# The message stage of a graph network: 13 groups of four tiles a row in place of four units

### What does this kernel compute?

```python
def _L3_gnn_ref(x, edge_index, edge_attr, W1, b1, W2, b2, W3, b3):
    src = edge_index[0]
    dst = edge_index[1]
    msg = jax.nn.relu(x[src] + edge_attr)
    aggr = jax.ops.segment_sum(msg, dst, num_segments=x.shape[0])
    h = (1.0 + EPS) * x + aggr
    h = jax.nn.relu(h @ W1.T + b1)
    h = jax.nn.relu(h @ W2.T + b2)
    return h @ W3.T + b3
```

### What was edited?

The stage works on 13 groups of four tiles a row instead of four units. There are two banks of 512 elements for the turned matrices (before, one pair used as a whole), three for the gathered rows, one accumulator for the whole row in place of one for each half, three buffers of turned matrices and of raw messages, and six of cut messages, all of them the stage's own. In its step b TensorE turns b, gathers b-1 and scatters b-5; ScalarE copies b and rectifies b-2; VectorE adds b, cuts b-1, and adds up the row once, three groups late. Edge features come in loads of 28 and 24 tiles. The scores and the attention stages keep their units. `done(row, b)` counts groups as `by_unit(row, u)` counts units.

```diff
@@ -1792,134 +1792,125 @@
 def message_first_phase(nc, k):
+    msg_of, msg_back = buffers(6)
+    (three, back3), (two, back2) = buffers(3), buffers(2)
     with Phase(nc, "message") as ph:
-        hot = [ph.sb(f"hot{b}", [P, 2, BT // 2, P, 2], BF16) for b in range(NB)]
-        sel_src = [ph.sb(f"sel_src{i}", [P, LONGEST, P], BF16) for i in range(2)]
-        edge = [ph.sb(f"edge{i}", [P, HALF, D], F32) for i in range(2)]
-        raw = [ph.sb(f"raw{i}", [P, LONGEST * D], F32) for i in range(2)]
-        room = 3 * LONGEST * D
-        msg = [ph.sb(f"msg{u}", [P, room], F32)[:] for u in range(2)] + \
-              [k.wide[:].rearrange("p c d -> p (c d)")[:, n * room:(n + 1) * room] for n in range(2)]
+        hot = [ph.sb(f"hot{i}", [P, 2, BT // 2, P, 2], BF16) for i in range(NB)]
+        sel_src = [ph.sb(f"sel_src{i}", [P, BT, P], BF16) for i in range(3)]
+        edge = [ph.sb(f"edge{i}", [P, b - a, D], F32) for i, (a, b) in enumerate(HALVES)]
+        raw = [ph.sb(f"raw{i}", [P, BT, D], F32) for i in range(3)]
+        msg = [ph.sb(f"msg{i}", [P, 3, BT, D], F32) for i in range(6)]
+        psT = [ph.ps(f"psT{i}", [P, BT * P], BF16) for i in range(2)]
+        psG = [ph.ps(f"psG{i}", [P, 512], F32) for i in range(3)]
+        acc = ph.ps("acc", [P, 512], F32)
+        turned, copied = ph.sem("turned"), ph.sem("copied", NB)
+        hot_in = [ph.sem(f"hot_in{b}") for b in range(NB)]
+        gathered, added, made = ph.sem("gathered", NB), ph.sem("added", NB), ph.sem("made", NB)
+        scattered, row_read = ph.sem("scattered", NB), ph.sem("row_read", 1)
+        rest_made, cut = ph.sem("rest_made"), ph.sem("cut", NB)
         thirds = ph.sb("thirds", [P, D], F32)
-        psT = ph.ps("psT", [P, 2 * 1024], BF16)
-        psG = [ph.ps(f"psG{i}", [P, 1024], F32) for i in range(2)]
-        acc = [ph.ps(f"acc{i}", [P, 512], F32) for i in range(2)]
-        turned, copied = ph.sem("turned"), ph.sem("copied", NU)
-        hot_in = [ph.sem(f"hot_in{b}") for b in range(NB)]
-        gathered, added, made = ph.sem("gathered", NU), ph.sem("added", NU), ph.sem("made", NU)
-        scattered, half_read = ph.sem("scattered", NU), ph.sem("half_read", 4)
-        rest_made, parted = ph.sem("rest_made"), ph.sem("parted", NU)
         here_in = [ph.sem(f"here_in{i}") for i in range(2)]
         ph.begin()
         rows = k.edge_rows.rearrange("(p t) d -> p t d", p=P)
-
-        def size(u):
-            return UNITS[u][1] - UNITS[u][0]
-
-        def part(u, m):
-
-            return msg[u][:, m * LONGEST * D:(m * LONGEST + size(u)) * D]
-
-        def unit_of_last(b):
-            return max(u for u, (first, end) in enumerate(UNITS) if first < (b + 1) * BT)
-
         with nc.Block() as block:
             @block.sync
             def _(eng):
                 with eng.Fori(0, CH) as row:
                     for b in range(NB):
-                        for half in range(2):
-                            if b == half * (HALF // BT):
-                                eng.wait_ge(added, by_unit(row, 2 * half + 1 - NU))
-                                eng.dma_start(edge[half][:], rows[:, bass.ds(row * SLOTS + half * HALF, HALF), :])\
-                                   .then_inc(here_in[half], 16)
-                        eng.wait_ge(scattered, by_unit(row, unit_of_last(b) - NU))
+                        for n, (first, end) in enumerate(HALVES):
+                            if b * BT == first:
+                                eng.wait_ge(added, done(row, end // BT - 1 - NB))
+                                eng.dma_start(edge[n][:], rows[:, bass.ds(row * SLOTS + first, end - first), :])\
+                                   .then_inc(here_in[n], 16)
+                        eng.wait_ge(scattered, done(row, b - NB))
                         eng.dma_start(hot[b][:].rearrange("p n q s m -> p (n q s m)"), kept_hots(k.kept_dst, row, b))\
                            .then_inc(hot_in[b], 16)
             @block.vector
             def _(eng):
-                def add(row, u):
-                    n, half = size(u), u // 2
-                    at = UNITS[u][0] - half * HALF
-                    eng.wait_ge(gathered, by_unit(row, u))
-                    eng.wait_ge(made, by_unit(row, u - 2))
-                    if u % 2 == 0:
+                def add(row, b):
+                    eng.wait_ge(gathered, done(row, b))
+
+                    eng.wait_ge(made, done(row, b - back3[b]))
+                    half = int(b * BT >= HALVES[0][1])
+                    first, last = (HALVES[half][n] for n in (0, 1))
+                    if b * BT == first:
                         eng.wait_ge(here_in[half], row * 16 + 16)
-                    eng.tensor_tensor(raw[u % 2][:, 0:n * D], psG[u % 2][:, 0:n * D], flat(edge[half][:, at:at + n, :]),
-                                      ALU.add).then_inc(added, 1)
-
-                def part_rests(row, u):
-
-                    eng.wait_ge(made, by_unit(row, u))
-                    eng.tensor_tensor(part(u, 1), part(u, 0), upper_halves(part(u, 0)), ALU.subtract)\
+                    s = b * BT - first
+                    eng.tensor_tensor(flat(raw[three[b]][:]), psG[three[b]][:, 0:BT * D],
+                                      flat(edge[half][:, s:s + BT, :]), ALU.add).then_inc(added, 1)
+
+                def part_rests(row, b):
+
+                    m = msg[msg_of[b]]
+                    high = m[:].rearrange("p n t d -> p (n t d)").bitcast(BF16)\
+                        .rearrange("p (n e two) -> p n e two", n=3, two=2)[:, :, :, 1]
+                    eng.wait_ge(made, done(row, b))
+                    eng.tensor_tensor(flat(m[:, 1, :, :]), flat(m[:, 0, :, :]), high[:, 0, :], ALU.subtract)\
                        .then_inc(rest_made, 1)
-                    eng.wait_ge(rest_made, row * NU + (u + 1))
-                    eng.tensor_tensor(upper_halves(part(u, 2)), part(u, 1), upper_halves(part(u, 1)), ALU.subtract)\
-                       .then_inc(parted, 1)
-
-                def add_half(row, u):
-                    if u % 2 == 1:
-                        half = u // 2
-                        eng.wait_ge(scattered, by_unit(row, u))
-                        eng.wait_ge(half_read, row * 4 + (2 * half + 4))
-                        eng.tensor_reduce(thirds[:], acc[half][:, 0:3 * D].rearrange("p (n c) -> p c n", n=3),
-                                          AX_X, ALU.add).then_inc(half_read, 1)
-                        eng.wait_ge(half_read, row * 4 + (2 * half + 5))
+                    eng.wait_ge(rest_made, row * NB + (b + 1))
+                    eng.tensor_tensor(high[:, 2, :], flat(m[:, 1, :, :]), high[:, 1, :], ALU.subtract)\
+                       .then_inc(cut, 1)
+
+                def add_row(row, b):
+                    if b == NB - 1:
+                        eng.wait_ge(scattered, done(row, b))
+                        eng.tensor_reduce(thirds[:], acc[:, 0:3 * D].rearrange("p (n c) -> p c n", n=3),
+                                          AX_X, ALU.add).then_inc(row_read, 1)
+                        eng.wait_ge(row_read, 2 * row + 2)
                         here = flat(k.sums[:, bass.ds(row, 1), 0:D])
-                        eng.tensor_tensor(here, here, thirds[:], ALU.add).then_inc(half_read, 1)
-
-                staged(eng, (0, add), (1, part_rests), (3, add_half), n=NU)
+                        eng.tensor_tensor(here, here, thirds[:], ALU.add).then_inc(row_read, 1)
+
+                staged(eng, (0, add), (1, part_rests), (3, add_row))
             @block.scalar
             def _(eng):
-                def copy(row, u):
-                    eng.wait_ge(turned, row * NU + (u + 1))
-                    eng.wait_ge(gathered, by_unit(row, u - 2))
-                    eng.copy(sel_src[u % 2][:, 0:size(u), :].rearrange("p t e -> p (t e)"), psT[:, 0:size(u) * P])\
-                       .then_inc(copied, 1)
-
-                def rectify(row, u):
-                    eng.wait_ge(added, by_unit(row, u))
-                    eng.wait_ge(scattered, by_unit(row, u - NU))
-                    eng.activation(part(u, 0), raw[u % 2][:, 0:size(u) * D], ACT.Relu).then_inc(made, 1)
-
-                staged(eng, (0, copy), (1, rectify), n=NU)
+                def copy(row, b):
+                    eng.wait_ge(turned, row * NB + (b + 1))
+                    eng.wait_ge(gathered, done(row, b - back3[b]))
+                    eng.copy(flat(sel_src[three[b]][:]), psT[two[b]][:]).then_inc(copied, 1)
+
+                def rectify(row, b):
+                    eng.wait_ge(added, done(row, b))
+                    eng.wait_ge(scattered, done(row, b - msg_back[b]))
+                    eng.activation(flat(msg[msg_of[b]][:, 0, :, :]), flat(raw[three[b]][:]), ACT.Relu).then_inc(made, 1)
+
+                staged(eng, (0, copy), (2, rectify))
             @block.tensor
             def _(eng):
-                def turn(row, u):
-                    eng.wait_ge(copied, by_unit(row, u - 1))
```

(48 more changed lines are left out.)

### Where does the old version spend its time?

The page is one execution under the profiler, slowest core; times in us unless marked ns, Lnnn a source line. Parts: engine busy times, 40 slices in busy tenths (PEclk is TensorE's granted clock), DMA queues, the critical chain, the costliest instruction groups (busy, mean ns, idle before and its releaser), DMA issues. The chain is left out here.

```text
span 6255.5 us, 221519 instructions
## 1 busy us (share of the span) xinstructions
PE 4205.9 (67%) x76964; PEld 3636.2 (58%) x77160; DVE 4737.7 (76%) x9087; ACT 2482.6 (40%) x8161; POOL 2198.6 (35%) x2033
## 2 busy tenths in 40 slices
PE   3566637996885888446676676677775566666666
PEld 3456536885884666335555555566664455555555
DVE  7999988997556999677888888799998444444444
ACT  0000005774884777246666666200000233333333
POOL 0355520001663777246666666444442000000000
PEclk6677768998998999767777777799998788888888
DMA  7600006995884666179999999899996555555553
GB/s 305 253 0 0 0 8 245 335 337 195 251 252 134 204 206 206 63 267 366 372 372 370 369 373 374 300 348 347 348 348 216 174 191 186 187 188 186 189 184 128
DMA packets 796470, 1466.54 MB, mean 234 GB/s; under 512 B 331790, under 2 KB 419358, under 8 KB 790096
## 3 DMA queue, kind: packets, MB, share of 16 engines
q1 hardware_dynamic: 744784, 1412.43, 64.2%
q0 software_dynamic: 51584, 52.90, 2.5%
HBM read 903.11 MB, written 561.90 MB: 234 GB/s over the span
## 5 line engine op out<-in xcount | busy, mean ns | idle before, releaser
L723 POOL DMA_INDIRECT edge_rows<-p_ranked_rows,p_ranked_index x686 | 795.3, 1159 | 458.4 <-DMA p_ranked_rows<-in_edge_attr 252.8
L937 ACT CAST p_conv_counts<-p_conv_psA 128x512 bf16<-128x512 f32 x1274 | 732.6, 586 | 240.0 <-PE p_conv_psA L958 198.7
L1850 DVE TENSOR_TENSOR p_message_raw<-p_message_psG,p_message_edge 128x896 f32<-128x896 f32 x196 | 200.8, 1025 | 683.5 <-PE p_message_psG L1906 683.5
L970 PE MATMUL p_conv_acc<-table,p_conv_counts 128*128 128x192 bf16 x5096 | 633.6, 246 | 57.1 <-DVE sums L917 57.1
L1880 ACT COPY p_message_sel_src<-p_message_psT 128x1792 bf16<-128x1792 bf16 x196 | 302.9, 1546 | 909.3 <-PE p_message_psT L1897 909.3
L1450 ACT ACTIVATE p_ranked_unused<-p_ranked_psR 128x128 bf16<-128x128 f32 x2548 | 663.2, 321 | 0.0
L131 DVE TENSOR_TENSOR p_conv_hot<-iota_twice,by_dst 128x512 bf16<-128x512 bf16 x1862 | 640.9, 417 | 8.4 <-PEq L104 4.5
L1450 ACT ACTIVATION_READ_ACCUMULATOR p_ranked_unused<-p_ranked_psR 128x1 f32 x2548 | 617.0, 254 | 0.0
L958 PE MATMUL p_conv_psA<-p_conv_hot 128*128 128x128 bf16 x5096 | 550.9, 219 | 41.0 <-DMA p_conv_hot<-kept_dst 26.8
L1473 PE MATMUL p_ranked_psQK<-qm,p_ranked_sel 128*128 (+1 forms) x7644 | 424.7, 184 | 130.5 <-DVE p_ranked_sel L1376 130.2
L723 POOL DMA_INDIRECT edge_rows<-p_attend_rows,p_attend_index x338 | 356.3, 1054 | 409.2 <-DMA p_attend_rows<-in_edge_attr 316.2
(11 more groups left out here) (308 smaller groups left out, 10262.5 us busy)
## 6 DMA issues: line engine op xcount, KB each, us to landing
kept_dst<-p_conv_hot SPq DMA_DIRECT2D x637, 256.0 KB, 2.4
p_message_hot<-kept_dst SPq DMA_DIRECT2D x637, 256.0 KB, 2.9
p_conv_hot<-kept_dst SPq DMA_DIRECT2D x343, 256.0 KB
hidden<-slot_rows SPq DMA_DIRECT2D x98, 896.0 KB
kept_sel<-p_ranked_sel SPq DMA_DIRECT2D x98, 896.0 KB
p_attend_sel<-kept_sel SPq DMA_DIRECT2D x98, 896.0 KB, 6.4
edge_rows<-sums SPq DMA_DIRECT2D x7, 11648.0 KB, 95.3
kept_src<-p_layer_hot SPq DMA_DIRECT2D x637, 128.0 KB
```

The lines of the kernel that those rows point to most:

```text
L723: eng.indirect_dma_start(k.edge_rows, bass.IndirectOffsetOnAxis(self.index[b][:, t:t + 1], 0), self.rows[b][:, t, :], None, bounds_check=k ...
L937: eng.copy(flat(counts[counts_of[b]][:]), psA[bank_of[b]][:]).then_inc(copied, 1)
L970: last = eng.matmul(acc[:, 0:3 * width].rearrange("p (a n c) -> p a n c", a=1, n=3), counts[counts_of[b]][:, j, :], table[:, inner, :, 0:w ...
L1850: eng.tensor_tensor(raw[u % 2][:, 0:n * D], psG[u % 2][:, 0:n * D], flat(edge[half][:, at:at + n, :]), ALU.add).then_inc(added, 1)
```

### How long did it take before?

| what | value |
|---|---|
| median of 3 runs | 6255.34 us (6251.61 to 6257.12) |
| profiled execution, its own time / span | 6257.23 us / 6255.5 us |
| busy in the span: PE, DVE, ACT, POOL | 4205.9, 4737.7, 2482.6, 2198.6 us |
| message stage, 4870 to 6212 us | 1342 us for 49 rows |
| busy in the stage: PE, PEld, DVE, ACT | 847.78, 772.69, 648.03, 459.28 us |
| granted clock, DMA share, GB/s in the stage | 0.81, 0.56, 186 |
| PE in the stage idle before the scatter, ended by DVE's last cut | 250.8 + 168.3 us, 195 times |
| PE in the stage idle before `turn`, ended by a load of one-hots | 137.3 us, of it 69.8 us once |
| ACT in the stage idle before its copy, ended by PE's `turn` | 909.3 us |

### What did the forecast say?

It took the gather-add-cut-scatter chain as the bound, then VectorE: 18.0 us a row plus 2.2 makes 20.2 against 27.3, saving 7.1 a row, 348 us in 49 rows. Forecast 5910 us, 8 times in 10 between 5800 and 6090.

### Did it help?

Run time went down by 8.0%.

| | before | after |
|---|---|---|
| median of 3 runs | 6255.34 us | 5757.19 us (5752.25 to 5758.96) |
| ratio | | 0.9203, 95% interval 0.9182 to 0.9224 |
| message stage, from 4870 us to its last scatter | 1344 us | 847 us |
| busy in it: PE / DVE / ACT | 849 / 648 / 459 us | 678 / 742 / 575 us |
| granted clock, DMA share, GB/s in it | 0.81, 0.56, 186 | 0.96, 0.84, 296 |

The change takes 498 us away, and 497 of them lie in the stage. A row of it falls from 27.2 to 17.1 us (first to last add of the stage: 4879.6 to 6206.5 us in the trace before, for 195 steps of a unit, four to a row; 4879.5 to 5714.6 us in the trace after, for 636 steps of a group, 13 to a row).

The account below looks back on a forecast made before the run.

Parts of the forecast that it names:

- The chain as the limit: Message stage: gather, add, cut and scatter of a unit run one after another, 27.28 us a row; the change removes this.
- The clock: TensorE in the message stage: at a granted clock of 0.81 its work is 17.3 us a row, 1.33 us a group.
- The fear itself: Message stage: TensorE held at 1.2 GHz, 28.0 us a row, 6290 us; gentler form 6095 us; slower given 0.09.
- The price of VectorE: VectorE in the message stage: passes of 0.42, 0.41, 0.51 us, 1.34 a group; with row sum 18.0 us a row.
- the supposed best case: Message stage: VectorE's 18.0 us a row alone sets the pace, giving 5800 us.
- The rest of a row: Message stage: 2.2 us a row added for imperfect overlap of VectorE and TensorE and for slow stretches.
- slow stretches: Scatters in the message stage: 12 matmuls take 2.10 us at 1.2 GHz, 1.21 at 2.4; part of the 2.2 us.
- DMA and ScalarE: Message stage: DMA, share 0.56, has room for 20 us a row (about 0.76); ScalarE needs less than VectorE.

### Why the change made the kernel faster, and why the prediction missed its size

The outcome first: 6255.34 us became 5757.19 us (ratio 0.9203), because TensorE no longer waits, unit by unit, for VectorE's cut of the messages. Before, the gather of one unit, its add, the cut of the unit ahead and that one's scatter ran one after another, 419 us of TensorE's idle time in the stage; and with those waits its granted clock was 0.81 on average, which stretched the gathers and scatters of that same chain. After, the scatter comes four groups behind its gather, the wait is gone, the clock is 0.96, and TensorE does the same work in 678 us instead of 849.

- **The chain as the limit: right, and shown.** The prediction said that gather, add, cut and scatter followed one another and that the change would take this chain apart. With the four units kept and only VectorE's order turned round, so that it cuts the last unit before it adds the next, the kernel took 5927.4 us: 326 of the 498 us by one line. With the 13 groups kept but the units' short lags and call order put back (scatter one group behind its gather instead of four, Relu one group behind its copy instead of two), it took 6741.7 us, 488 us slower than the kernel before in the same round. So small groups as such do not pay; what pays is the distance between the steps of the chain. That the size of a group matters by how much distance the buffers allow and how often a chain is paid is argued from this. One reading was loose: the four steps are not those of one unit. VectorE's program adds the unit just gathered before it cuts the unit ahead, and this order, not the data, tied the scatter to the gather; that is why swapping two calls gave so much.
- **The clock: part of the gain, though the prediction counted it only as a risk.** It kept TensorE at 0.81 in its sum, and feared that TensorE, never full, might be held at 1.2 GHz and the time end at 6290 us. Sixteen matmuls that nobody reads, put in front of each scatter of the kernel before, raised the clock from 0.81 to 0.99 and took 192 us away, with all the order of the work as it was. Some 300 of the 498 us did not come back by the clock alone. How the change's own gain divides between the two is not shown, since taking out the waits raises the clock as well. The fear itself came true in another kernel: groups with short lags ran the whole stage at 0.50. There TensorE waited 0.90 and 1.10 us for VectorE in two steps read from the timeline, 2.99 us apart. The Trainium skill's page "TensorE: Matmul & The Clock Gate", section "What's actually happening", says that the throttled clock is the default and activity releases it. The filler's 0.99 agrees; in the kernel at 0.50, TensorE was busy for 1205 of 1829 us and the clock stayed at that level.
- **The price of VectorE: the step that failed.** The prediction added up the lengths of three passes, 0.42, 0.41 and 0.51 us, to 1.34 us a group and 18.0 us a row, took that for the floor and set 5800 us, the floor's time, as the low end of its range. The measured lengths are 418, 417 and 450 ns: two were near, and the last was too long by 0.06 us. But lengths in the trace are not steps: a pass that has no wait of its own starts up to 0.1 us before the one ahead has ended. The measured step of a group is 1.125 us where VectorE runs without waits, 14.6 us a row in place of 17.4. That is 2.8 us a row, 137 us in 49 rows, of the 153 us by which 5910 was too high; and with it the supposed best case, 5800 us, was no floor. It could be read from the trace before: an add of 0.96 us began at 5511.16 and the subtraction behind it at 5512.04, 0.88 us later.

```profile
5511.16 0.96 DVE L1850 TENSOR_TENSOR p_message_raw<-p_message_psG,p_message_edge 128x768 f32<-128x768 f32 x1 [3.29 <-PE p_message_psG L1906]
...
5512.04 1.08 DVE L1856 TENSOR_TENSOR p_message_msg<-p_message_msg 128x896 f32<-128x896 f32 x1
```

The Trainium skill's page "VectorE: DVE Perf Modes", section "Two Vector instructions with no wait between them", lists cases in which the next instruction is held until every earlier one has finished. Its section "The DRAIN you can't avoid" says that the next operation does not start until the pipeline has emptied, and that one that is not held starts earlier. Here the 0.33 us between the starts of add and subtraction, both 0.42 us long, agree with the earlier start.

- **The rest of a row: near in size, by luck.** The prediction put 2.2 us a row on the overlap of two equally busy engines and on slow stretches. VectorE is busy 742/49 = 15.1 us of a row of 17.1: 2.0 us. But neither reason held: at a clock of 0.96 TensorE's work is 678/49 = 13.8 us a row, not the 17.3 of the sum, and slow stretches play little part. About half of the 2.0 us is the wait for one-hot loads: SyncE's program issues loads in order, and those behind an edge load wait until VectorE is through with the old edge features. With the edge loads issued by GpSimd the kernel took 5710.6 us, 42 to 47 us less, 0.9 to 1.0 us a row, and TensorE's wait for one-hots fell from 88 to 9 us. Another 0.5 us a row is a wait of VectorE for ScalarE's Relu, 24.3 us in 48 times. By the trace it stands behind a wait of that Relu for a scatter, once a row (51.8 us, 48 times): with 13 groups on six message buffers, `buffers(6)` gives the second group of a row the buffer that the last group of the row before used, two groups earlier, while all others come back to a buffer after five to seven groups. No run took this wait out.
- **DMA and ScalarE: rightly not taken as the limit, but not free.** DMA's share rose to 0.84 where 0.76 was expected at a slower row, and ScalarE was busy 575 of 847 us. That VectorE alone does not set the row shows in one more kernel. With three quarters of VectorE's second subtraction left out (the third part of three tiles in four stays zero) the kernel took 5727.5 us: of 107 us of VectorE's work less only 30 were kept. The trace has the rest in VectorE's waits, for gathers (95.1 us instead of 42.6) and for the Relu (38.9 instead of 24.3), while TensorE's wait for one-hots stayed (92.7 against 88). That these loads hold the row once VectorE is lighter is argued from this; no run had both the lighter subtraction and the edge loads apart.
- **The second bank for the turned matrices: no part of the gain.** With one bank the kernel took 5757.3 us.

What stays open: the last 170 us between units with the better order (5927.4 us) and groups (5757.2 us) were not taken apart by a run. The traces place them in waits of VectorE for ScalarE's Relu (345 us against 24) and of TensorE for one-hots (163 us against 88 behind the first); that finer groups remove them is argued from this.

### What carries over to other kernels?

Before cutting work into finer or coarser pieces, follow one piece through the engines and ask what each waits for in program order; here swapping two calls on VectorE gave two thirds of what a new tiling gave (326 of 498 us), and the finer tiling with the old lags was 488 us slower than no change. When a stage is to be priced by the engine that fills it, take start to start times of back-to-back instructions from the timeline, not the sum of their lengths. And where TensorE waits inside a chain that holds its own matmuls, count the clock as part of the wait's price: here 192 us, had back by matmuls that nobody reads.

### What did the runs show of the hardware?

- With 13 groups a row and short lags, TensorE's clock stood at 0.50 for a whole stage of 1829 us although it was busy for 1205 of them by the records (whose matmuls last longer at that clock). Its waits for VectorE were short, 0.93 us on average and 1.3 at most, but there were 588 of them in 637 groups.
- VectorE's passes of 256 f32 elements, 417 to 450 ns long, follow one another in 0.33 to 0.34 us when the next has nothing to wait for, and in 0.45 us when it waits on a semaphore for the one ahead.
- DMA moved 362 to 423 GB/s in 25 of 40 slices of 1 us read from the changed kernel's stage, and 296 GB/s over the whole stage.
- GpSimd took over two loads a row from SyncE without any change in what is loaded, and the kernel took 42 to 47 us less.
